# Twelve score-stack loads of a group placed three to a pass instead of all together, in an attention kernel

### What is the reference?

```python
x = x + 0.5 * ffn(layernorm(x))
x = x + attn(layernorm(x))
x = x + 0.5 * ffn(layernorm(x))

# attn
q = rope(proj(Wq, bq)); k = rope(proj(Wk, bk)); v = proj(Wv, bv)
scores = jnp.einsum('bhqd,bhkd->bhqk', q, k) * Hd ** -0.5
ctx = jnp.einsum('bhqk,bhkd->bhqd', softmax(scores), v)
```

### What was edited?

SyncE no longer issues a group's twelve loads in one run at the head of a group. In each of the four passes it issues three of them, each after a fixed number of key blocks of that pass (3, 7 and 13) has been scored. The loads of group 1 are issued before pass 0 (they came after pass 0), and those of group g + 2 go into group g. SyncE's loop over the groups is written out by a Python loop.

```diff
+    PLACES = (3, 7, 13)
...
-            def load_stacks(g):
+            def load_rows(g, piece, at):
+
+                r, which = divmod(piece, 2)
+                stack, part = ((q_stack, Q_PART), (k_stack, K_PART))[which]
...
+                sp.dma_start(dst, src).then_inc(stack_s, 16)
+
+            def load_spaced(g, m, qc, places):
+
                 at = (g % RING) * SLOT
-                if not (isinstance(g, int) and g < RING):
-                    sp.wait_ge(score_s, (g - RING + 1) * QC * KB * 2)
-                wait(sp, stack_s, g * LOADS)
-                for r in range(len(Q_PART)):
-                    for stack, part, which in ((q_stack, Q_PART[r], 0), (k_stack, K_PART[r], 1)):
...
-                        sp.dma_start(dst, src).then_inc(stack_s, 16)
+                if not isinstance(g, int):
+                    at = sp.snap(at)
+                if qc == 0 and places[0] == PLACES[0]:
+                    wait(sp, stack_s, g * LOADS)
+                for place in places:
+                    sp.wait_ge(score_s, m * (KB * 2) + place * 2)
+                    load_rows(g, qc * len(PLACES) + PLACES.index(place), at)
...
-            load_stacks(0)
+            for piece in range(LOADS // 16):
+                load_rows(0, piece, 0)
             for piece in range(4):
                 load_v(0, piece)
             store_rows(0)
+            for piece in range(LOADS // 16):
+                load_rows(1, piece, SLOT)
 
             def chunk(m, g, qc):
 
                 last = isinstance(g, int) and g == GROUPS - 1
+                ahead = not (isinstance(g, int) and g >= GROUPS - 2)
+                if ahead:
+                    load_spaced(g + 2, m, qc, PLACES[:2])
                 if not last or qc < QC - 1:
                     store_rows(m + 1)
                 if not (isinstance(m, int) and m == 0):
                     store_ctx(m - 1)
+                if ahead and qc < QC - 1:
+                    load_spaced(g + 2, m, qc, PLACES[2:])
                 if qc == QC - 1 and not last:
                     for piece in range(4):
                         sp.wait_ge(pv_s, m * KB + 4 * piece + 4)
                         load_v(g + 1, piece)
+                if ahead and qc == QC - 1:
+                    load_spaced(g + 2, m, qc, PLACES[2:])
 
             for qc in range(QC):
                 chunk(qc, 0, qc)
-                if qc < 2:
-                    load_stacks(1 + qc)
-            with sp.Fori(1, GROUPS - 2) as g:
-                load_stacks(g + 2)
+            for g in range(1, GROUPS - 2):
                 for qc in range(QC):
                     chunk(g * QC + qc, g, qc)
```

More of the change, by code:

```diff
@@ L897, in _ @@
         def _(sp):
-            def load_stacks(g):
-                at = (g % RING) * SLOT
-                if not (isinstance(g, int) and g < RING):
-                    sp.wait_ge(score_s, (g - RING + 1) * QC * KB * 2)
-                wait(sp, stack_s, g * LOADS)
-                for r in range(len(Q_PART)):
-                    for stack, part, which in ((q_stack, Q_PART[r], 0), (k_stack, K_PART[r], 1)):
-                        rows = (g % QC) * (QUAD * HD) + (part * 2 + which) * D
-                        src = qk_dram[bass.ds(g // QC, 1), bass.ds(rows, QUAD * HD), :].rearrange("b (j d) t -> d (b j) t", d=HD)
-                        dst = stack[HD * r:HD * (r + 1), bass.ds(at, SLOT)].rearrange("p (j t) -> p j t", j=QUAD)
-                        sp.dma_start(dst, src).then_inc(stack_s, 16)
+            def load_rows(g, piece, at):
+                r, which = divmod(piece, 2)
+                stack, part = ((q_stack, Q_PART), (k_stack, K_PART))[which]
+                rows = (g % QC) * (QUAD * HD) + (part[r] * 2 + which) * D
+                src = qk_dram[bass.ds(g // QC, 1), bass.ds(rows, QUAD * HD), :].rearrange("b (j d) t -> d (b j) t", d=HD)
+                dst = stack[HD * r:HD * (r + 1), bass.ds(at, SLOT)].rearrange("p (j t) -> p j t", j=QUAD)
+                sp.dma_start(dst, src).then_inc(stack_s, 16)
+            def load_spaced(g, m, qc, places):
+                at = (g % RING) * SLOT
+                if not isinstance(g, int):
[5 more added lines that the diff above has]
+                    load_rows(g, qc * len(PLACES) + PLACES.index(place), at)
             def load_v(g, piece):
```

### What did one profiled run look like?

One profiled execution on the slowest core, in us unless ns is written; L12 is line 12 of the kernel. 1 busy time (PEld: TensorE's weight loads), 2 busy tenths in 40 slices (PEclk: granted clock), 3 DMA queues, 4 the chain that ended last, 5 costly groups with the idle time before them and its releaser, 6 DMA issues. The chain is left out here.

```text
span 4174.8 us, 121175 instructions
## 1 busy us (share of the span) xinstructions
PE 3903.6 (94%) x48128; PEld 2219.4 (53%) x48128; DVE 3507.7 (84%) x6453; ACT 2583.5 (62%) x3018; POOL 568.3 (14%) x971
## 2 busy tenths in 40 slices
PE   7999995789999999999999999999999999799999
PEld 6777775234434444444444444444444444388888
DVE  6888885788989889898998989889898999366675
ACT  4444442266767667676777767677676777645544
POOL 3665656100000000000000000000000000011111
PEclk9999998699999999999999999999999999899999
DMA  3333323253031230303203032130312000111211
GB/s 97 100 105 99 102 97 104 30 65 50 7 47 29 28 47 10 47 7 50 42 15 47 7 50 36 19 50 7 47 30 27 20 7 20 39 56 65 70 62 40
DMA packets 160136, 196.02 MB, mean 47 GB/s; under 512 B 22304, under 2 KB 122272, under 8 KB 159776
## 3 DMA queue, kind: packets, MB, share of 16 engines
q1 hardware_dynamic: 159776, 190.31, 20.9%
HBM read 113.98 MB, written 75.50 MB: 45 GB/s over the span
## 5 line engine op out<-in xcount | busy, mean ns | idle before, releaser
L1123 DVE TENSOR_REDUCE b_maxes<-b_banks 128x1 f32<-128x512 f32 x4096 | 2553.9, 683 | 290.1 <-PE b_banks L996 180.9
L1096 ACT ACTIVATE b_probs<-b_banks 128x1024 f32<-128x1024 f32 x2048 | 1985.9, 1021 | 884.9 <-PE b_banks L1053 879.0
L996 PE MATMUL b_banks<-b_k_stack,b_q_stack 96*32 96x512 bf16 x16384 | 1531.8, 388 | 82.3 <-DMA b_k_stack<-qk_dram 41.4
L1053 PE MATMUL b_banks<-b_q_stack,b_k_stack 99*32 99x512 bf16 x16384 | 1294.7, 383 | 44.9 <-issue 42.6
L1013 PE MATMUL b_banks<-b_probs,b_v 128*32 128x512 f32 x8192 | 1095.9, 599 | 7.1 <-issue 6.5
L996 PEld LDWEIGHTS b_banks<-b_k_stack,b_q_stack 96*32 96x32 bf16 x16384 | 493.3, 96 | 978.0 <-issue 425.0
L1053 PEld LDWEIGHTS b_banks<-b_q_stack,b_k_stack 99*32 99x32 bf16 x16384 | 490.2, 97 | 462.4 <-issue 60.6
L974 POOL TENSOR_TENSOR b_shift_parts<-b_shift,b_one 128x16 bf16<-128x16 f32 x64 | 14.3, 223 | 2743.5 <-DVE b_shift L1126 2743.5
L1013 PEld LDWEIGHTS b_banks<-b_probs,b_v 128*32 128x32 f32 x8192 | 276.3, 111 | 197.9 <-issue 14.1
L192 PE MATMUL a_banks<-w_w_hi,a_hT_hi 128*128 128x256 f32 x512 | 147.2, 287 | 4.6 <-DVE a_hT_lo L320 4.5
L192 PE MATMUL c_banks<-w_w_hi,c_hT_hi 128*128 128x256 f32 x512 | 145.6, 284 | 2.1 <-issue 2.1
(11 more groups left out here) (171 smaller groups left out, 4178.4 us busy)
## 6 DMA issues: line engine op xcount, KB each, us to landing
qk_dram<-a_parts SPq DMA_DIRECT2D x16, 1536.0 KB, 5.9
b_q_stack<-qk_dram SPq DMA_DIRECT2D x96, 256.0 KB, 13.3
b_k_stack<-qk_dram SPq DMA_DIRECT2D x96, 256.0 KB, 14.8
v_dram<-a_v_sb SPq DMA_DIRECT2D x16, 1024.0 KB, 4.3
b_v<-v_dram SPq DMA_DIRECT2D x64, 256.0 KB, 3.3
ctx_dram<-b_ctx_sb SPq DMA_DIRECT2D x64, 256.0 KB, 2.5
c_raw<-ctx_dram SPq DMA_DIRECT2D x16, 1024.0 KB, 5.0
b_q_stack<-b_shift_t SPq DMA_DIRECT2D x768, 1.0 KB
```

The source lines that it names most:

```text
L996: last = pe.matmul(bank_of(place)[VW * c:VW * (c + 1), :], q_stack[0:SR, qat + VW * c:qat + VW * (c + 1)], k_stack[0:SR, kat:kat + CH], st ...
L1053: last = pe.matmul(banks[VW * c:VW * (c + 1), j, :], k_stack[:, kat + VW * c:kat + VW * (c + 1)], q_stack[:, qat:qat + CH], start=True, st ...
L1096: act.activation(probs[:, kb % 2, 2 * half:2 * half + 2, :], banks[:, 2 * half:2 * half + 2, :], ACT.Exp, scale=SCORE_SCALE).then_inc(exp_ ...
L1123: dve.reduce_max(maxes[:, pair, piece:piece + 1], bank_of(place), axis=X).then_inc(freed_s, 1)
```

### What were the times without the change?

| what | value |
|---|---|
| time, median of 3 runs | 4182.16 us (4175.87 to 4184.85) |
| the profiled execution | 4176.55 us |
| its span | 4174.8 us |
| TensorE matmul busy (PE) | 3903.6 us, 94% |
| VectorE busy (DVE) | 3507.7 us, 84% |
| ScalarE busy (ACT) | 2583.5 us, 62% |
| granted TensorE clock, mean | 0.969 |
| DMA queue of all loads and stores (q1) | 190.31 MB, 20.9% of 16 engines |
| DMA queue of kind "instruction" (q8) | 5.54 MB, 0.6% |

### Faster or slower?

New time over old: 0.9719, so faster.

The changed kernel takes 4062.28 us (median of 4 runs, 4060.34 to 4063.38) against 4179.01 us for the kernel before: 116.7 us less, ratio 0.9719, 95% interval 0.9702 to 0.9736. The span of the profiled execution falls from 4174.8 to 4059.1 us, by 115.7 us.

What follows compares the result with a forecast made beforehand. The prediction took TensorE to bound the attention stage, held up by runs of stack loads. Thirteen groups (94 to 104 us) and group 0 (about 8 us) sum to 102 to 112 us off; taking 105, it forecast 4077 us, range 4058 to 4110.

Steps and rivals of the forecast that it cites:

- the loss of matmuls in the stretches with a run of loads: Attention stage: a stretch with a load run has 2564 matmuls, 109/2673 of 176 us lost, 7.2 us; the worst 11.9 us.
- TensorE bounds the stage: Attention stage, quiet stretch 3288 to 3464: TensorE busy 175.27 of 176 us at clock 1.00, with 2673 matmuls.
- a stop is a wait for its own code: Shortly after a group's twelve stack loads start, TensorE stands 4.71 us on "issue", waiting for its unrolled code.
- the clock is halved behind it: After the stop in a group's load run, the clock falls to half and TensorE's instructions run slow.
- The slow eight matmuls: Right after the stop, eight L1053 matmuls take 1.49 us, where the undisturbed rows have 0.61.
- a single stack load starves nothing: Single stack loads spread over the passes were expected to fit without holding TensorE up.
- The rival: Any single load starves code fetch; all four passes stop 4.7 us plus slow stretch: 183 us more, 4365 us; slower 0.03.
- a V load of the same 256 KB: Single V loads land in 3.3 us, at ends of passes that lose nothing in the quiet stretch.
- Thirteen groups: Attention stage: thirteen groups at 7.2 to 8.0 us each give 94 to 104 us off.
- Group 0: 825 to 1000 us: two load runs, about 250 matmuls lacking, 16 us; one run stays, so about 8 us goes.
- SyncE's longer code: SyncE's longer code, from the changed kernel, may cost a little; no size given.

### Why was the prediction right?

It forecast 4077 us, in a range of 4058 to 4110, from the loss of matmuls in the stretches with a run of loads; 4062.28 us were measured. The main cause of the 116.7 us: the run of twelve score-stack loads at the head of each group held back the instruction blocks of TensorE, the engine that sets the time of the attention stage. It stood 19 times, for 78.8 us in all, and ran slowly behind the stops, at the lower clock of 1.2 GHz for 88.7 us in all, which made up the 40.6 us by which its matmuls were busy for longer. Of these stops 18 ended within 2 us after an instruction block that was 4 to 11 us late had been moved. With three loads spread over each pass one stop of 3.4 us and 3.4 us at the lower clock are left. Putting back the run of twelve, with SyncE's program still written out, gave 4189.67 us, no better than the kernel before.

- That TensorE bounds the stage, that a stop is a wait for its own code, and that the clock is halved behind it: right. At one stop the block due at about 1002.2 us came at 1012.1, TensorE stood for 4.7 us, and then its clock was 0.50. The slow eight matmuls (1.49 us) were set against 0.61 us undisturbed; the row cited for 0.61 is that of two matmuls right behind the stop, but eight undisturbed ones take 0.61 us too.
- That a single stack load starves nothing: right. From 1000 to 3400 us no wait for issue is left. The rival, that any load stops TensorE in all four passes (4365 us, which counts the stops of 4.7 us alone and not the slow stretch that it names), would have shown there. The reason given was half right: a V load of the same 256 KB was taken as the measure, but it goes into 128 partitions and a stack load into 16. Alone they land in 4.0 and 4.2 us; in a run it matters a lot. With sixteen added loads into 128 partitions per group the kernel took 4065.12 us, with thirty added copies from DRAM to DRAM 4065.43 us, and with twelve added loads into 16 partitions each, into a tile that nothing reads, 4233.94 us. So what the prediction read as TensorE waiting for its code "behind the loads" is, more narrowly, waiting behind a run of writes into few partitions: those move at 119 to 130 GB/s with the DMA engines full, and the code blocks wait with them. Whether it is their narrowness itself or the time for which they queue (18.2 us from issue to landing, against 6.7 for the wide loads and the copies) stays open.
- Thirteen groups, one run of loads taken away in each, at 94 to 104 us: measured 104 us by the count of matmuls, the upper end.
- Group 0, sized at 8 us with one of its two runs kept: this term was too small. The stretch from 825 to 1000 us does 2660 matmuls in place of 2408, 16.6 us; some is given back ahead of it, where the remaining run still makes a stop of 3.4 us. What is left of the 116.7 us beside the thirteen groups is 12.5 us. With 105 taken from a sum of 102 to 112, these two terms make the 11.7 us by which the gain was underestimated; the other 3 us of the 14.7 by which 4077 us was too high lie in the time before, 4182.16 us when the forecast was made and 4179.01 beside the result. 4062.28 lies within the range.
- SyncE's longer code: no cost seen with the loads spread. Alone, with the run of twelve kept, it made the kernel 0.19% slower (0.07% to 0.30%), with the stops of the profiled execution 6.5 us longer in sum.

### What carries over to other kernels?

TensorE, with its long written-out program, took 16.4 KB of code over the DMA engines every 8.4 us or so here: such a program needs them all the time. Idle time put down to "issue", followed by a stretch at the lower clock, in the middle of a steady loop, is worth laying beside the DMA line of the same microseconds: here the stops fell into runs of loads, in the windows shown with a DMA share of 1.03 to 1.09 at only 119 to 130 GB/s. Loads into few partitions should be spread out or, where the layout allows it, made wider; wide loads or copies between DRAM tensors at 300 GB/s and more, each landing 6.7 us (median) after its issue, did no harm in the same place.

### What did the runs show of the hardware?

- A full DMA share tells nothing of how late the code comes: at 0.98 (thirty copies from DRAM to DRAM, 303 GB/s) and 1.04 (sixteen loads into 128 partitions, 345 GB/s) blocks came 13.2 us apart at the most, where 8.4 is usual, and TensorE did not stop; at 1.05 (twelve loads into 16 partitions each, 119 GB/s) they were 10 us late.
- TensorE had about 5 us of code in hand (an estimate): a block 10 us late gave a stop of 4.7 us, one 4.4 us late gave none.
- Whether a run does harm depends on where the code's blocks fall: with two runs of six loads per group, groups from 1352 to 2056 us lost nothing and the group from 1000 us lost 15 us.
- A stop of 4.7 us cost 7.0 us, because the clock fell to 0.50 and stayed there for about 4.7 us more. All stops together left it there for 88.7 us.
